# Attention and quantised feed-forward in one pipeline: other places for three shared-bank units, and another order of scores in two slots

### Which function is being tuned?

```python
# x: (16, 512, 256); 16 heads of 16; all float32
y = layernorm(x)
q, k, v = y @ wq + bq, y @ wk + bk, y @ wv + bv      # split into heads
q, k = rope(q), rope(k)
attn = softmax(q @ k.T * 16 ** -0.5)                 # 512 x 512 for each head
x = x + (attn @ v) @ wo + bo
f = layernorm(x)
f_scale = maximum(max(abs(f), axis=-1), 1e-12) / 127   # rhs_scale likewise, per column
x = x + (round(f / f_scale) @ round(rhs / rhs_scale)) * f_scale * rhs_scale
```

### Which lines change?

The last v unit goes from A to E of its slot (offset -9). The turn of xq goes from C to E of its slot (offset 41), and VectorE moves it out in one copy, where ScalarE did it in two. The first half of ffn goes from A to E of offset 42, and the second half from E of offset 42 to C of offset 43. The final addition, the store and the load of the residual come one slot later. In the slots 0 and 4 of every 16 the second pair of row scores precedes the third block of transposed scores.

```diff
-LOAD_RES, ADD_BO = 28, 30
+LOAD_RES, ADD_BO = 29, 30
-FINAL_ADD, STORE = 43, 44
+FINAL_ADD, STORE = 44, 45
...
-    + [("v", n, -12 + n, E) for n in range(3)] + [("v", 3, -9, A)]
+    + [("v", n, -12 + n, E) for n in range(4)]
...
-    + [("xqT", 0, 41, C)]
-    + [("ffn", 0, 42, A), ("ffn", 1, 42, E)]
+    + [("xqT", 0, 41, E)]
+    + [("ffn", 0, 42, E), ("ffn", 1, 43, C)]
...
-NEXT_TO_LAST = {LOAD_RES: 13, ADD_BO: 15, ...
+NEXT_TO_LAST = {LOAD_RES: 12, ADD_BO: 15, ...
...
     # ScalarE
-                elif name == "xqT":
-                    nc.scalar.copy(xqT[:, 0, :], shared[:, :].bitcast(BF16)[:, 0:T])
-            def rest_of_xqT(s):
-                found = UNIT_AT.get((s, C))
-                if found is not None and found[0] == "xqT":
-                    nc.scalar.copy(xqT[:, 1, :], shared[:, :].bitcast(BF16)[:, T:2 * T]).then_inc(shared_free, 1)
...
                 exp(s, 3)
-                rest_of_xqT(s)
                 unit(s, E)
...
     # VectorE
+                elif name == "xqT":
+                    nc.vector.tensor_copy(xqT[:, :, :], shared[:, :].bitcast(BF16).rearrange("p (k t) -> p k t", k=KT)).then_inc(shared_free, 1)
...
     # TensorE
                 unit(s, A)
-                transposed_scores(s, 2)
-                row_scores(s, 1)
+                if s % 16 in (0, 4):
+                    row_scores(s, 1)
+                    transposed_scores(s, 2)
+                else:
+                    transposed_scores(s, 2)
+                    row_scores(s, 1)
                 products_with_v(s, True)
```

More of the change, by code:

```diff
@@ L66 @@
 LAST = B - 1
-NEXT_TO_LAST = {LOAD_RES: 13, ADD_BO: 15, LN2_REUSE: 27, 33: 27, 34: 28, 35: 29, LN2_APPLY: 30, QUANT_MAX: 31}
+NEXT_TO_LAST = {LOAD_RES: 12, ADD_BO: 15, LN2_REUSE: 27, 33: 27, 34: 28, 35: 29, LN2_APPLY: 30, QUANT_MAX: 31}
 IN_LAST = {LOAD_RES: 12, ADD_BO: 15}
@@ L598, in unit @@
                 found = UNIT_AT.get((s, pos))
-                if found is None or found[0] not in ("xT", "q", "k", "maxT", "xqT"):
+                if found is None or found[0] not in ("xT", "q", "k", "maxT"):
                     return
@@ L800, in unit @@
                 found = UNIT_AT.get((s, pos))
-                if found is None or found[0] not in ("v", "maxT", "wo", "ffn", "rhs"):
+                if found is None or found[0] not in ("v", "maxT", "wo", "xqT", "ffn", "rhs"):
                     return
```

### What did one profiled run look like?

The page is one execution under the profiler, slowest core; times in us unless marked ns, Lnnn a source line. Parts: engine busy times, 40 slices in busy tenths (PEclk is TensorE's granted clock), DMA queues, the critical chain, the costliest instruction groups (busy, mean ns, idle before and its releaser), DMA issues.

```text
span 1125.1 us, 16425 instructions
## 1 busy us (share of the span) xinstructions
PE 1043.8 (93%) x5610; PEld 444.5 (40%) x5610; DVE 856.1 (76%) x1184; ACT 764.3 (68%) x1469; POOL 606.8 (54%) x652
## 2 busy tenths in 40 slices
PE   5469999999999999999999999999999999999974
PEld 2223434444444444444344444444444444432232
DVE  5597777778878787777878787877878787788735
ACT  1146777778777777777677777867777776767731
POOL 2262454746475666647476574647557564732231
PEclk9689999999999999999999999999999999999987
DMA  4312043433323343332424333232334323133111
GB/s 126 119 57 71 16 135 58 122 82 89 96 63 108 73 132 79 99 101 63 108 53 131 77 115 87 84 90 68 113 77 129 81 87 94 45 109 78 31 38 38
DMA packets 95076, 96.24 MB, mean 86 GB/s; under 512 B 15250, under 2 KB 90898, under 8 KB 94994
## 3 DMA queue, kind: packets, MB, share of 16 engines
q1 hardware_dynamic: 91682, 92.31, 29.8%
q10 hardware_dynamic: 3312, 2.89, 0.9%
HBM read 27.00 MB, written 8.88 MB: 32 GB/s over the span
## 4 chain that ended last, share of the span: by engine, by line
PE 76%; DVE 12%; ACT 5%; issue 4%; POOL 1%; DMA 1%; ACTq 0%; SPq 0%; DVEq 0%; POOLq 0%
PE y_acc L1156 19%; PE scoresT L1123 17%; PE scores L1138 15%; PE shared L1107 12%; PE shared L1098 9%; DVE rowmax L845 5%; ACT probs L635 3%; DVE f_amax L910 1%; DVE f L828 1%; PE shared L1064 1%; PE shared L1091 1%; PE scores L1202 1%; ACT xqT L619 1%; DMA k_stack<-parts 1%; DVE y_recip L898 1%
## 5 line engine op out<-in xcount | busy, mean ns | idle before, releaser
L845 DVE TENSOR_REDUCE rowmax<-scores 128x2 f32<-128x1024 f32 x512 | 618.8, 1219 | 151.1 <-PE scores L1138 149.2
L635 ACT ACTIVATE probs<-scoresT 128x512 f32<-128x512 f32 x1024 | 598.8, 602 | 183.0 <-PE scoresT L1123 169.8
L1123 PE MATMUL scoresT<-q_stack,k_stack 98*128 98x512 bf16 x1024 | 387.2, 383 | 15.5 <-ACT probs L635 11.5
L1138 PE MATMUL scores<-k_stack,q_stack 96*128 96x512 bf16 x1024 | 308.6, 383 | 10.0 <-DVE rowmax L845 7.4
L1156 PE MATMUL y_acc<-probs,v_ones 128*17 128x512 f32 x2016 | 265.3, 598 | 0.2 <-ACT y_quad L661 0.2
L1123 PEld LDWEIGHTS scoresT<-q_stack,k_stack 98*128 98x128 bf16 x1024 | 98.1, 97 | 230.1 <-ACT probs L635 165.3
L1138 PEld LDWEIGHTS scores<-k_stack,q_stack 96*128 96x128 bf16 x1024 | 100.5, 99 | 108.3 <-DVE rowmax L845 12.8
L611 ACT ACTIVATE qk<-shared,bqk 128x256 f32<-128x256 f32 x120 | 57.3, 478 | 58.6 <-PE shared L1098 58.6
L477 POOL TENSOR_TENSOR parts<-qk,parts 128x1024 bf16<-128x1024 f32 x30 | 64.0, 2133 | 58.4 <-ACT parts L649 58.4
L507 POOL TENSOR_TENSOR f<-x,f 128x1024 f32<-128x1024 f32 x14 | 33.2, 2374 | 110.0 <-DVE f L828 110.0
L520 POOL TENSOR_TENSOR parts<-qk,sin_sb 128x512 f32<-128x512 f32 x30 | 38.5, 1284 | 96.8 <-ACT qk L611 96.8
(11 more groups left out here) (146 smaller groups left out, 954.3 us busy)
## 6 DMA issues: line engine op xcount, KB each, us to landing
q_stack<-parts SPq DMA_DIRECT2D x192, 128.0 KB
k_stack<-parts SPq DMA_DIRECT2D x186, 128.0 KB
xn<-in_L_attn_x_dram SPq DMA_DIRECT2D x16, 512.0 KB, 7.9
y_raw<-y_quad SPq DMA_DIRECT2D x120, 64.0 KB
yT<-recips SPq DMA_DIRECT2D x30, 256.0 KB
x<-in_L_attn_x_dram SPq DMA_DIRECT2D x15, 512.0 KB, 4.2
out_dram<-f SPq DMA_DIRECT2D x14, 512.0 KB, 5.2
q_stack<-maxparts SPq DMA_DIRECT2D x128, 4.0 KB, 1.7
```

The costliest lines, as they stand in the source:

```text
L635: nc.scalar.activation(probs[:, h % 8, kt, :], scoresT[kt % 2][:, :], ACT.Exp, scale=SCALE).then_inc(exp_done, 1)
L845: nc.vector.tensor_reduce(rowmax[:, g % 2, col:col + 2], scores[pair][:, :, :], AX.X, ALU.max).then_inc(rowmax_done, 1)
L1123: nc.tensor.matmul(scoresT[kt % 2][:, :], k_stack[:, b % 2, h, kt * P:(kt + 1) * P], q_stack[:, b % 2, h, :], start=True, stop=True).then_ ...
L1138: last = nc.tensor.matmul(scores[pair][:, u, :], q_stack[0:ROWS, b % 2, h, qt * P:(qt + 1) * P], k_stack[0:ROWS, b % 2, h, :], start=True, ...
```

### What were the times without the change?

| | before |
|---|---|
| time, median of 3 (lowest, highest) | 1128.02 us (1127.24, 1129.18) |
| the profiled execution: time, span | 1127.06 us, 1125.1 us |
| TensorE matmul busy | 1043.8 us, 93% |
| VectorE busy | 856.1 us, 76% |
| ScalarE busy | 764.3 us, 68% |
| GpSimd busy | 606.8 us, 54% |
| granted TensorE clock, mean | 0.977 of full |
| chain that ended last, by engine | TensorE 76%, VectorE 12%, ScalarE 5% |
| VectorE row maximum, one | 1.22 us |
| VectorE scale and reciprocal after the row maximum of f | 0.17 and 0.18 us |
| TensorE unit of q, start to end | 1.03 to 1.13 us |

### What happened to the run time?

New time over old: 1.0151, so slower.

The changed kernel takes 1145.23 us, median of 4 runs (1143.48 to 1146.2), beside 1127.7 us (1127.24 to 1129.18) for the kernel before: ratio 1.0151, 95% interval 1.0134 to 1.0169. It is slower by 17.5 us.

A forecast was written before the change was run, and what follows sets the result against it. TensorE was taken to bound the kernel, some 64 us per batch. From 1128 us, +14 (v), +6 (ffn) and -8 (swap) gave 1140, taken as 1139 us, 8 times in 10 between 1126 and 1150.

The forecast's parts named there:

- The move of v: At E of slot 7 VectorE reaches this move late; the turn of x comes 1.1 us later in 13 batches: +14 us.
- The move of ffn: Slot 11: second q unit waits about 1.6 us, less 1.2 us from slots 8 to 10; 14 batches, +6 us.
- The swap: Slots 0 and 4: the wait of 0.18 us and a similar one go, estimated 0.5 us; 15 batches, -8 us.
- the hidden part: Slots 0 and 4: counted with the two removed waits in the estimated 0.5 us; not given a size of its own.
- the later final addition: Final addition and load, one slot later: off the path, with slots to spare; no term in the sum.
- The strongest counter-argument: Both moves come in time as VectorE catches up; about 1 us of pauses removed per batch, 1114 us; chance of faster 0.17.

### Why was the prediction right, and where it missed?

**The main cause.** The change puts two moves of the shared PSUM bank behind other work in VectorE's own order, and TensorE has too little to do meanwhile. This costs 2.86 us per batch in the steady part: with VectorE's list changed alone, so that it moves v ahead of the maximum of f, the kernel took 1125.8 us instead of 1145.2, and a batch 64.27 us instead of 65.70; with the two halves of ffn put back alone it took 1121.8 us, and a batch 64.27 as well; with both, 1105.3 us and 62.84. Against it stand the pauses that the change removes, 1.65 us per batch. The difference, 1.21 us, times ten batches is the 12.1 us that the two traces show there, and two thirds of the whole. Of the 1.43 us of ffn, VectorE's order alone is 0.61: with only that move put ahead of the row maximum a batch took 65.09 us, and a pause of 0.75 us stayed, because TensorE has one block of scores to do during a move of 0.88 us.

**The move of v: right per batch, one batch too many.** The forecast had the bank come free 1.1 us later than the turn of x had started before, over 13 batches, +14 us net. In the traces the time from the products with v in slot 7 to the turn of x went from 3.98 us (609.38 to 613.36) to 4.97 (616.24 to 621.21), +0.99 us. The pause occurs in 12 batches and not in 13, since behind the last maximum of f in that slot no x is left to turn: 11.9 us. The pause itself is 1.4 us from start to start; against it stands mainly a short wait for exponentials before slot 8, which v at A had left and v at E fills.

**The move of ffn: right per batch, two batches too many.** Forecast was a wait of 1.6 us less 1.2 us given back in slots 8 to 10, over 14 batches, +6 us. From the first to the second q unit TensorE needed 1.84 us before (626.48 to 628.32) and 3.88 after (632.74 to 636.62), of which 0.45 is the half of ffn that now stands between them: 1.59 us. From the turn of x to the first q unit it needed 13.12 us and then 11.53, of which the same 0.45 is the half that left: 1.14 us given back. Net +0.45 us. Here too the traces hold 12 such pauses and not 14, because the last batches have no q unit behind the half of ffn: 5.4 us. The two q units in the kernel before, without a wait between them:

```profile
626.48 1.13 PE L1098 MATMUL shared<-xnT,wq_sb 128*128 128x256 f32 x4
...
628.32 1.03 PE L1098 MATMUL shared<-xnT,wq_sb 128*128 128x256 f32 x4
```

**The swap: right in sign, too large.** The step "by an estimate 0.5 us together with the hidden part", -8 us in 15 batches, is the term that was mis-sized the most. Alone in the kernel before the swap made 4.8 us, 0.38 us per batch. The waits in the two slots (0.18 and 0.21 us) were what was to be had: slot 0 went from 4.05 to 3.86 us and slot 4 from 3.90 to 3.71. The block of row scores that slid in front ran through, but behind the third block of transposed scores the products with v then came 0.47 us after the start of that block in slot 0 (589.11 to 589.58) and not 0.31 as elsewhere (592.32 to 592.62), 0.10 of it a wait for ScalarE to move the sums of the earlier products, so some of the hidden part came back at the next step.

**The end of the kernel: not in the sum.** The forecast held that the later final addition is off the path and has slots to spare. That fails in the last batches, where TensorE has no q and k units left and slots are short. The change moved GpSimd's final addition (2.4 us, both inputs in SBUF) next to VectorE's scaling of y (1.2 us, both inputs in SBUF too). Here GpSimd began at 1028.24 us and VectorE at 1028.80; VectorE took 2.91 us instead of 1.22 and TensorE waited 2.61 us for the row maximum behind it:

```profile
1028.24 2.38 POOL L507 TENSOR_TENSOR f<-x,f 128x1024 f32<-128x1024 f32 x1 [9.43 <-DVE f L821]
```

```profile
1028.80 2.91 DVE L896 TENSOR_TENSOR yT<-y_raw,yT 128x1024 f32<-128x1024 f32 x1 [0.64 <-DMA yT<-recips]
```

```profile
1032.90 0.60 PE L1131 MATMUL scores<-k_stack,q_stack 96*128 96x512 bf16 x2 [2.61 <-DVE rowmax L838]
```

TensorE's granted clock, 1.00 until 1033.7 us, was then 0.50, that is 1.2 GHz, from 1033.8 to 1037.0, and 1.00 again after; in the same place of the kernel before it stayed 1.00. From the output projection of batch 12 to that of batch 13 the kernel needed 61.12 us instead of 58.80: +2.3 us. In the steady batches the scaling began 0.17 us ahead of the addition, so GpSimd was the one that stood (3.28 us instead of 2.37), and nobody waits for GpSimd there. No run took this overlap away by itself, but two took it away along with something else. With only VectorE's move of ffn put ahead of the row maximum, the addition ended at 1022.68 and the scaling, from 1022.54, took 1.23 us; TensorE's wait for the row maximum fell to 1.44 us, its clock stayed at 1.00, and the stretch took 58.79 us, as before the change. In the kernel with ffn back in place the addition (1010.12 to 1012.50) and the scaling (from 1014.01) lay apart, the scaling took 1.23 us, and the wait was 1.3 us. One batch later the same overlap stands again in the changed kernel: the scaling took 2.85 us and TensorE waited 4.35 us for it, against 1.21 and 2.53 before. This cost nothing against the kernel before, since from the output projection of batch 13 to that of batch 14 both needed about the same (38.27 us before, 38.10 after), but with ffn back in place that stretch took 36.97 us.

The sum of the measured terms, with the swap as it measured alone, is 11.9 + 5.4 - 4.8 + 2.3 = 14.8 us, beside 17.5 measured and 12 forecast. The forecast of 1139 us thus rested on the right two causes and came out 6 us low. The swap was taken 3 us too large and the 2.3 us of the tail were left out; the batches counted too many hid 2.7 us of that, which is luck. Another 2.7 us are placed by no run. In the two traces the last stretch, from the output projection of batch 14 on, is 1.9 us longer (53.48 before, 55.36 after), but the kernel with v moved ahead, whose instructions there are the same, took 53.34 us for it, and the other kernels between 53.3 and 54.4. So these 1.9 us are no effect of the change that the runs establish.

The strongest counter-argument, that VectorE catches up while TensorE has work, failed because TensorE had 0.22 us of work left where VectorE had 1.5 us in front of the move. With v moved ahead in VectorE's list and ffn back in its old places, so that neither pause is left, its gain was even too small: 1 us per batch guessed and 1.65 measured, 1114 us guessed and 1105.3 measured.

### What carries over to other kernels?

A unit of work that shares a bank with its successor has two places: the one in the list of the engine that fills the bank and the one in the list of the engine that empties it. Before moving the first, read from the timeline what the emptying engine will do ahead of the move, sum it from the rows, and compare with the work that the filling engine has left; a share of 76% busy says nothing about it. If the new place is otherwise good, reorder the emptying engine as well: here that alone, for v, turned 1.5% slower into 0.2% faster. Where the filling engine has too little work to cover even the move itself, as with ffn, reordering brings back only a part, and the unit is better left in its old place: both measures together gave 2.0% faster.

When a change shifts a large operation of GpSimd by a slot, look at what VectorE does in the new slot, and at the last batches by themselves, where the slots are short.

### What was unexpected of the hardware?

Two element-by-element operations with both inputs in SBUF, one on GpSimd and one on VectorE, ran one after the other and not side by side, and whichever began second paid. In the changed kernel's steady batches, GpSimd's timeline and VectorE's:

```profile
636.65 3.27 POOL L507 TENSOR_TENSOR f<-x,f 128x1024 f32<-128x1024 f32 x1 [12.73 <-DVE f L821]
```

```profile
636.48 1.21 DVE L896 TENSOR_TENSOR yT<-y_raw,yT 128x1024 f32<-128x1024 f32 x1
```

In the kernel with VectorE's order changed for ffn, the other way round, GpSimd and then VectorE:

```profile
632.44 2.40 POOL L507 TENSOR_TENSOR f<-x,f 128x1024 f32<-128x1024 f32 x1 [12.13 <-DVE f L821]
```

```profile
633.40 2.52 DVE L896 TENSOR_TENSOR yT<-y_raw,yT 128x1024 f32<-128x1024 f32 x1
```

In the first pair GpSimd ends 2.23 us after VectorE has ended (637.69, 639.92), about its own full length; in the second VectorE ends 1.08 us after GpSimd (634.84, 635.92). The Trainium skill, SBUF — State Buffer, section "Who interferes with whom", says that a VectorE instruction with two SBUF inputs contends with a GpSimd instruction that reads SBUF, and that "Issue order, not op shape, decides who blocks." The traces agree in both orders, with 3.27 instead of 2.37 us and 2.52 instead of 1.22 us.

VectorE moved the turned rows of xq, 1024 bf16 numbers per partition from PSUM, in 0.68 us in one copy, where ScalarE had taken 0.59 us twice. So the work moved to VectorE cost it 9.5 us in 14 copies, and TensorE waited for none of them.

A pause of 2.61 us on TensorE was followed by a granted clock of 0.60 over the next 4 us and one of 4.35 us by 0.66 over the next 5. One of 2.53 us, in the kernel before, was followed by 1.00 over the next 5 us, but the same pause of 2.55 us, in the kernel with the swap alone, by 0.62 over the next 4.5 (1068.5 to 1073.0 us). So the length of such a pause alone does not tell whether the clock falls behind it.
